# Pairing the two 64-row strips of attention products, and remainders padded to 96 rows, in a two-block transformer kernel

### What is the reference?

```python
ada = silu(c) @ W_ada + b_ada                       # shift, scale, gate, twice
h = layernorm(x) * (1 + scale_msa) + shift_msa
q, k, v = split(h @ W_qkv + b_qkv)                  # block 1: no bias
x = x + gate_msa * (softmax(q @ k.T / 3) @ v @ W_proj + b_proj)    # per head
h = layernorm(x) * (1 + scale_mlp) + shift_mlp
x = x + gate_mlp * (act(h @ W_fc1 + b_fc1) @ W_fc2 + b_fc2)        # gelu, then silu
```

### Which lines change?

Five edits.

1. **Padding.** `w_qkv_r` and `hT_r` have 96 rows (SR) in place of 17, zeros in the added weight rows; the products L1124 and L1131 thus run over 96 rows. DVE clears the weight tile first, and SP waits for that before it loads W_qkv. `acol` and `agate` keep 17 rows, but do all products of 128 rows first and then all of 17.
2. **Pairs.** The units u and u+1 of `max` and `scores`, which hold an even and an odd head, are one PE step with two banks: their products are issued alternately, even strip, odd strip, after both banks are free. The planner takes two banks for such a step.
3. **Masks.** The mask product over 128 rows becomes products over 64 rows, in the strip of the unit's heads, first of queries 0 to 63 (all 128 columns of the diagonal tile) and then of queries 64 to 127 (64 columns only, the others would add zeros). POOL makes their operands `half_id` and `half_mask` after its other fills.
4. **Planner.** It charges 100 ns when PE goes between a strip product, a `pv` and anything else (`SWITCH`), prefers to stay (`STICK`), and has other values in `HOLD`, `CALM` and `HASTE`; so the order of all engines is new.
5. **Fills first.** DVE fills its constants before it waits for the conditioning vector; POOL drops one early mask tile and waits for the first `hn` before its later fills.

```diff
-HOLD = {"attend": 4, "max": 4, "shift": 2}
-OTHERS, CALM = 3, 5
+HOLD = {"attend": 5, "max": 4, "shift": 2}
+OTHERS, CALM = 3, 4
+PAIRED = ("max", "scores")
+SWITCH, STICK = 100, 2000
...
-        w_qkv_r = [sb(f"w_qkv_r{l}", [R + 1, 3 * C]) for l in range(L)]
+        w_qkv_r = [sb(f"w_qkv_r{l}", [SR, 3 * C]) for l in range(L)]
...
-        hT_r = sb("hT_r", [R + 1, T])
+        hT_r = sb("hT_r", [SR, T])
...
+            sp.wait_ge(qkv_cleared, 1)
             sp.dma_start(w_qkv[0][:, :], w[0:P, :]).then_inc(qkv_in[0], 16)
...
+            nc.vector.memset(w_qkv_r[0][:, :], 0.0).then_inc(qkv_cleared, 1)
             nc.vector.memset(cond_r[:, 3, :], 1.0)
-            dve.wait_ge(cond_in, 32)
-            nc.vector.tensor_scalar(cond[:, 1, :], cond[:, 0, :], 0.5, None, ALU.mult)
-            nc.vector.tensor_scalar(cond_r[0:R, 1, :], cond_r[0:R, 0, :], 0.5, None, ALU.mult).then_inc(silu_ready, 1)
...
             nc.vector.memset(aT_r[:, :], 1.0).then_inc(outputs_filled, 1)
 
+            dve.wait_ge(cond_in, 32)
+            nc.vector.tensor_scalar(cond[:, 1, :], cond[:, 0, :], 0.5, None, ALU.mult)
+            nc.vector.tensor_scalar(cond_r[0:R, 1, :], cond_r[0:R, 0, :], 0.5, None, ALU.mult).then_inc(silu_ready, 1)
...
-                    for k in range(2):
-                        pe.wait_ge(ada_in[l][0 if l else k], 48)
-                        c0 = (3 * k + GA) * C
-                        o = bank[:, k * C:(k + 1) * C]
-                        nc.tensor.matmul(o, cond_w[:, b, :], w_ada[l][:, c0:c0 + C], start=True, stop=False)
-                        ins = nc.tensor.matmul(o, cond_wr[:, b, :], w_ada_r[l][:, c0:c0 + C], start=False, stop=True)
+                    for w, c in ((w_ada[l], cond_w), (w_ada_r[l], cond_wr)):
+                        for k in range(2):
+                            pe.wait_ge(ada_in[l][0 if l else k], 48)
+                            c0 = (3 * k + GA) * C
+                            ins = nc.tensor.matmul(bank[:, k * C:(k + 1) * C], c[:, b, :], w[:, c0:c0 + C],
+                                                   start=(c is cond_w and k == 0), stop=(c is cond_wr and k == 1))
...
+                    for i in range(n):
+                        for v, heads, o in units:
+                            rows, pair = strip(heads[i])[0], strip(heads[i])[3]
+                            ins = nc.tensor.matmul(o[:, i * w:(i + 1) * w], QS[b][rows, h // 2 + pair, qt * P:(qt + 1) * P],
+                                                   KS[b][rows, h // 2 + pair, 0:w], start=(i == 0), stop=(l == 0))
...
+                        for i in range(2):
+                            for v, heads, o in units:
+                                rows = strip(heads[0])[2]
+                                o = o[:, 0:n * w].rearrange("p (j k) -> p j k", j=n)[:, :, w - P + i * SLOT:w]
+                                ins = nc.tensor.matmul(o, half_id[rows, i, :], half_mask[rows, i, 0:n, i * SLOT:P],
+                                                       start=False, stop=(i == 1))
```

### What does the profiler show before the change?

One profiled execution on the slowest core, in us unless ns is written; L12 is line 12 of the kernel. 1 busy time (PEld: TensorE's weight loads), 2 busy tenths in 40 slices (PEclk: granted clock), 3 DMA queues, 4 the chain that ended last, 5 costly groups with the idle time before them and its releaser, 6 DMA issues.

```text
span 360.0 us, 6221 instructions
## 1 busy us (share of the span) xinstructions
PE 326.9 (91%) x2212; PEld 166.1 (46%) x2212; DVE 219.9 (61%) x493; ACT 201.1 (56%) x412; POOL 98.2 (27%) x208
## 2 busy tenths in 40 slices
PE   0599999999999999889999999899999999888776
PEld 0446855334243253453423455474445344445666
DVE  6415293476588898778357588848242576754373
ACT  1242030462967968946567767917415676677152
POOL 6458000285800001001180013014471133221000
PEclk9999999999999999989989999989985999999969
DMA  6710000000000000000000000000000000000101
GB/s 159 206 34 1 2 0 3 0 1 2 0 2 0 2 1 3 0 2 0 0 3 0 3 2 0 3 0 2 1 2 0 2 2 2 2 0 2 33 3 33
DMA packets 5522, 4.58 MB, mean 13 GB/s; under 512 B 698, under 2 KB 5057, under 8 KB 5492
## 3 DMA queue, kind: packets, MB, share of 16 engines
q1 hardware_dynamic: 5492, 4.18, 4.2%
HBM read 3.59 MB, written 0.59 MB: 12 GB/s over the span
## 4 chain that ended last, share of the span: by engine, by line
PE 78%; ACT 11%; DVE 5%; issue 4%; DMA 0%; POOL 0%; ACTq 0%; SPq 0%; DVEq 0%
PE OB L1206 14%; PE PB L1165 10%; PE PB L1185 9%; PE PB L1151 8%; PE PB L1248 6%; ACT probs L855 4%; PE PB L1124 4%; PE PB L1123 4%; PE PB L1173 3%; PE PB L1213 3%; PE PB L1130 2%; PE PB L1131 2%; PE PB L1114 2%; ACT xh L890 2%; PE PB L1105 2%
## 5 line engine op out<-in xcount | busy, mean ns | idle before, releaser
L1024 DVE TENSOR_REDUCE negm<-PB 128x1 f32<-128x512 f32 (+2 forms) x224 | 132.8, 645 | 55.1 <-PE PB L1173 29.0
L855 ACT ACTIVATE probs<-PB 128x512 f32<-128x512 f32 (+1 forms) x224 | 112.0, 577 | 48.1 <-PE PB L1185 32.7
L1206 PE MATMUL OB<-probs,V 128*10 128x512 f32 (+3 forms) x512 | 60.6, 548 | 2.2 <-POOL probs L776 1.1
L1185 PE MATMUL PB<-QS,KS 56*128 56x512 bf16 (+3 forms) x256 | 57.0, 358 | 4.9 <-ACT probs L855 2.6
L1165 PE MATMUL PB<-KS,QS 54*128 54x512 bf16 (+3 forms) x256 | 60.2, 370 | 1.1 <-DVE negm L1024 0.4
L776 POOL TENSOR_SCALAR_AFFINE_SELECT probs<-probs 128x512 f32<-128x512 f32 x32 | 20.5, 642 | 73.3 <-ACT probs L855 73.2
L1185 PEld LDWEIGHTS PB<-QS,KS 56*128 56x128 bf16 x256 | 14.6, 95 | 48.4 <-issue 28.7
L1151 PE MATMUL PB<-identb,rowsT 128*128 128x128 bf16 x384 | 34.5, 247 | 0.4 <-ACT xh L890 0.3
L1151 PEld LDWEIGHTS PB<-identb,rowsT 128*128 128x128 bf16 x384 | 26.9, 111 | 12.9 <-issue 10.2
L1165 PEld LDWEIGHTS PB<-KS,QS 54*128 54x128 bf16 x256 | 15.7, 95 | 35.4 <-issue 23.6
L844 ACT COPY QS<-PB 128x512 uint32<-128x512 uint32 x31 | 18.2, 586 | 21.5 <-PE PB L1151 21.1
(11 more groups left out here) (118 smaller groups left out, 455.1 us busy)
## 6 DMA issues: line engine op xcount, KB each, us to landing
X<-in_x SPq DMA_DIRECT2D x2, 288.0 KB, 3.6
out<-X SPq DMA_DIRECT2D x4, 144.0 KB, 1.9
xh<-in_L_cond_W_ada SPq DMA_DIRECT2D x2, 216.0 KB
xh<-in_L_cond_Wa SPq DMA_DIRECT2D x1, 432.0 KB
at<-in_L_cond_W_fc SPq DMA_DIRECT2D x1, 288.0 KB
xh<-in_L_cond_W SPq DMA_DIRECT2D x1, 288.0 KB
w_fc<-in_L_cond_W_fc SPq DMA_DIRECT2D x1, 288.0 KB
w_fc<-in_L_cond_W SPq DMA_DIRECT2D x1, 288.0 KB
```

The source lines that it names most:

```text
L855: nc.scalar.activation(probs[:, kt % 2, heads_of(heads), q0:T], bank_of(item)[:, 0:n * (T - q0)].rearrange("p (j q) -> p j q", j=n), ACT.E ...
L1024: nc.vector.tensor_reduce(negm[:, g % 2, qt, heads_of(heads)], bank[:, 0:n * w].rearrange("p (j k) -> p j k", j=n), AX.X, ALU.max, negate= ...
L1185: ins = nc.tensor.matmul(bank[:, i * w:(i + 1) * w], KS[b][rows, h // 2 + pair, kt * P:(kt + 1) * P], QS[b][rows, h // 2 + pair, q0:T], st ...
L1206: ins = nc.tensor.matmul(OB[CT * j:CT * j + VW, q0:T], V[b][:, kt, h + j, :], probs[:, kt % 2, j, q0:T], start=(kt == 0), stop=(kt == NT - 1))
```

### How fast was the old version?

| | |
|---|---|
| median of 3 runs | 359.89 us (359.69 to 363.69) |
| the profiled execution | 361.75 us, of which the span from first to last instruction is 360.0 us |
| PE busy | 326.9 us (91%), 2212 matmuls |
| DVE busy | 219.9 us (61%) |
| ACT busy | 201.1 us (56%) |
| POOL busy | 98.2 us (27%) |
| mean granted TensorE clock | 0.957 of full |

### What was predicted before the run?

PE was taken to set the pace, priced by distances between starts. Savings of 15 us up to 68 us, 23 later and 4 from the clock took 42 from 361.75, giving 319.8, as a median 318 us; range 303 to 338.

### Did it help?

New time over old: 0.8445, so faster.

The changed kernel takes **305.89 us** (median of 4 runs, 304.33 to 306.43), the kernel before 361.79 us in the same comparison: ratio 0.8445, interval 0.8366 to 0.8523. The forecast was 318 us, in a range of 303 to 338. The profiled execution of the changed kernel took 304.33 us, of which the span is 302.3 us. Executions of one kernel differ by some per cent, the longer ones often with a lower mean clock (pairs_alone: 0.927 at 354.88 us, 0.951 at 347.02), so all ratios are of the faster executions alone, while medians are of all.

What follows compares the result with a forecast made beforehand.

Steps and rivals of the forecast that it cites:

- A, padding: q, k and v products: padded remainders save 0.38 us each, 0.55 in the first stretch; 13.5 us, bounds 0 and 16.
- The third rival: q, k and v products: padding does nothing because each same-row load stays exposed; 329 us, chance 0.05.
- B, conditioning: Gate and `acol` products: fewer changes between 128 and 17 rows save 0.6 and 0.3 us each; 3.5 us.
- C, fewer changes of kind: PE's order: changes of kind fall from 428 to 241, 103 counted here at 0.10 us; 10.3 us, floor half.
- D, pairs: Strip products: pairing 160 lone ones of 512 saves 80 slots, 11.8 us; taken as 14, ceiling twice 11.8.
- E, masks: Mask products: a pair's columns take 0.17 us instead of 0.22; 1.5 us, nothing if small products have a floor.
- F, the start: Kernel start: DVE's fills put first bring silu 3.3 us earlier, near 6.3 us; 0 if POOL holds the fills.
- What passes through: Up to 68 us 15 us count in full; of 31 us between 68 and 330, three quarters pass, 23 us.
- The clock: First stretch: a rise to 2.4 GHz in q, k and v products shortens the rest by 0 to 8 us; taken as 4.
- The fourth rival: Whole kernel: all PE savings pass and the clock rises at once; median 306 us, chance 0.14 for under 309.
- The second rival: Strip pairs: PE's waits for two banks cost 0.22 us each; median 374 us, chance 0.07 including a failed reordering.
- The first: 68 to 330 us: readers take over, half of 31 us passes, clock stays low; median 329 us, chance 0.22.

Runs made afterwards that it cites:

- pairs_alone: Changed kernel with 17-row remainders, late fills, 128-row masks, the planner's old numbers and no charge, so mainly the strip pairs remain: 347.13 us, ratio 0.9553 to the kernel before.
- b_padded: Kernel before with remainder operands of 96 rows, the cleared weight tile and SP's wait for it: 337.95 us, ratio 0.9411.
- a_mask128: Changed kernel with block 1's masks again as two products of 128 rows per pair: 307.96 us, ratio 0.8603 to the kernel before.
- a_noswitch: Changed kernel with the planner's SWITCH and STICK both at 0, so a new order: 325.57 us, ratio 0.9066 to the kernel before.
- a_same_strip: Changed kernel with single heads paired 0 with 2 and 1 with 3, both products in the same strip: 320.74 us (314.38 to 325.28).
- a_oldhaste: Changed kernel with the planner's offsets table (HASTE) of the kernel before: 321.58 us, ratio 0.885 to the kernel before.
- a_warm: Changed kernel with added products of constants, results unused, while PE waits at the start: 304.43 us, ratio 0.8508 to the kernel before.
- a_one_bank: Changed kernel in which PE waits for a pair's second bank only before that bank's first product: 304.18 us, ratio 0.851 to the kernel before.
- a_rows17: Changed kernel with remainder operands w_qkv_r and hT_r back at 17 rows, same order: 322.08 us, ratio 0.8973 to the kernel before.
- b_warm: Kernel before with added products of constants, results unused, while PE waits at the start: 358.82 us, ratio 0.9827.
- b_fills_first: Kernel before with DVE's fills ahead of its scaling of the conditioning vector, nothing else: 358.45 us, ratio 0.9929.

### Why was the prediction right, and where it was low?

**What bounds the kernel** held: PE, with a price that is the distance between starts. Its busy time in the middle fell by 41.5 us, and the middle got 35.8 us shorter, 86% of that.

**A, padding.** Right in size: 0.97 and 1.92 us a tile against 0.98 and 1.96. Its upper bound, 16 us, is 15.2 by its own terms (24 x 0.38 + 8 x 0.76). At 2.4 GHz a padded product of 144 columns takes 0.12 us and one of 288 columns 0.24, a quarter of the tile: twice the columns, twice the time, so nothing is left over for a load. So the rule weighed there (the Trainium skill, TensorE: Matmul & The Clock Gate, section The mechanism), that a load overlaps a running product only when their row groups differ, fails here for float32 products of 128 and 96 rows; the measurement decides. The same section also lets a load go ahead when it targets the background weight buffer, and no run here shows whether that is the way it went. The third rival falls. What A lacked is its effect on the clock, some 11 us in b_padded.

**B, conditioning.** An `agate` takes 38.29 - 36.91 = 1.38 us in the changed kernel, at 2.4 GHz:

```profile
36.91 0.76 PE L1146 MATMUL PB<-xh,cond_w 128*128 128x144 f32 x4
37.60 0.75 PE L1146 MATMUL PB<-U,cond_wr 17*128 17x144 f32 x4
38.29 0.39 PE L1212 MATMUL PB<-KS,QS 54*128 54x512 bf16 x2
```

3.10 us before. The 2.5 us forecast is its price at 1.2 GHz. The kernel before has one more gate product at 2.4 GHz, and it takes 79.69 - 77.92 = 1.77 us:

```profile
77.92 0.51 PE L1105 MATMUL PB<-xh,cond_w 128*128 128x144 f32 x2
...
79.69 1.05 PE L1206 MATMUL OB<-probs,V 128*10 128x512 f32 x8
```

So the edit gives 0.39 us, four changes of 0.10, and the clock the other 1.3 of the 1.7 us. Part of the first stretch's gain is also work that moved: before, three gate products lie ahead of the first `scores` product, after only two. No run tried B alone.

**C, fewer changes of kind.** The count was right (428 and 241 in the traces). As a price it can be checked in a_mask128: 61 changes and 1.5 us of columns are 7.6 us, and PE's busy time rose by 8.2, of which the clock may have up to 1.7. But the prediction priced the planner's charge by its changes alone. a_noswitch puts back 23 of them and costs 20 us. The order's other effect, on PE's waits for the readers, stood in no term.

**D, pairs.** Right: there are 95 pairs more (248 against 153). D counted 160 lone products of the old order and took 14 us, since others would be split by banks. The traces have 206 products without a partner before (391 columns on average) and 16 after (240 columns), and half of the difference is 16 us at 0.43 ns a column. a_same_strip shows the mechanism: 19.4 us more for 132 pairs less.

**E, masks.** Right in size, 0.32 to 0.17 us; with the changes that C holds, 2 to 4 us.

**F, start.** Right: silu at 6.17 us against 6.3 forecast, and q and k at 13.15 (by 14.5 forecast).

**What passes through.** Three quarters was low. PE's terms for the middle were 31 us. By the clock records, and the lengths up to 72 us, the middle stood at the lower level for 29 us before (67.1 to 72.1, then 154 to 157, 181 to 185, 233 to 236 and 267 to 280) and for 7 after, worth at most 11 us. 41.5 - 11 = 30.5 us of work is near the 31. The readers took less than assumed: 5.7 us of new idle time, where a quarter of 31 is 8. DVE has 169.5 of 227 us, 75%, the share worked out for the case that all passes. It passed with a table of offsets made for this order; with the old one, a_oldhaste, the middle is 242 us.

**The clock** is the mis-sized term: 4 us, from 0 to 8, in the first stretch only. By lengths and records the kernel before ran at the lower level for some 88 us (14.9 to 72, 154 to 157, 181 to 185, 233 to 236, 267 to 280 and 342 to 348), the changed one for some 30 (10.3 to 18.8, 25.7 to 35.9, 190 to 193, 220 to 223 and 287 to 292); the 26 us in the expectation of a_warm are too few. Of this PE gets back at most half of 58 us. The profile's mean clock of the kernel before, 0.957, counts its first 72 us as full speed. In the first stretch the forecast was 15 + 4 = 19, and it was 22.5; the first exponential came at 45.0 us, before the forecast 50. In the middle no clock was priced, up to 11 us. The two misses are 3.5 and 12.8 us (35.8 less 23); with 0.6 us lost in the tail they make up the 15.7 us by which the sum fell short of the spans' difference (57.7). So the forecast was right on the parts and low on two shares.

The fourth rival (all passes, the clock rises at once) was given 306 us, and 305.89 was measured. That is in part luck. In the first stretch the clock rose only at 18.8 us and fell again at 25.7, in the middle 86% passed and not all, and the clock gained where this rival had nothing. Its sum of 54 us was 3.7 short of the spans' difference; the median of the changed kernel, 1.6 us above its profiled run where the forecast took off 1.9, made up for it.

**The second rival** (waiting for two banks) fell with a_one_bank, at some 0.02 us a pair. **The first** (readers take over) did not occur over the whole, though it did in the first stretch from 28 us on, without a loss.

**Do the parts add up?** Alone on the kernel before: padding 21, pairs 16, fills 2.6 us. With 16 for the table (a_oldhaste) and 2 for the masks this is 58 us, against 56 measured. The last two were taken off the changed kernel and not put on the other, and single undoings cost 16, 15, 20, 16 and 2 us, 69 together. So the edits share gains, and the closeness of 58 to 56 is no proof.

**Open.** How the gain of the order (a_noswitch, a_oldhaste) divides between waits and clock, since the one moves the other; where in the kernel pairs alone gain; which property of the old order let the clock fall at 267 us; and whether two banks ahead of time help the planner or only do no harm.

### What carries over to other kernels?

Pad a short remainder with zeros when products of full rows stand on each side (here 17 rows to 96, beside 128), and pair products of different strips even if PE must wait for a second bank, as long as that wait is far below what a pair saves (0.02 against 0.15 us here). Both are visible as distances between starts, before anything is run. When one engine gets faster, remake the order's tables too: the same five edits with the old table of offsets gave 16 us less, with more waits of PE for the readers and a lower clock. And where durations show TensorE at its lower level for a quarter of the span, price its rise as a term of its own, over the whole kernel.

### What did the hardware show?

- A float32 product of 17 rows next to one of 128 rows cost 0.40 us more than one of 96 rows with zeros (1.37 against 0.97 us for the two), though it has less to compute.
- Whether TensorE rose to 2.4 GHz depended on which products were issued, and not on idle time alone. The kernel before stayed at 1.2 GHz from 14.9 to 72 us with PE busy for 55.5 of the 56.8 us up to 71.7, its tiles of 128 and 17 rows among them. With these tiles padded and nothing else changed but the clearing of the weights, it rose at 20.7 us (b_padded); in the changed kernel it rose between 18.1 and 18.9 us, and with 17 rows there not before 43.5 us (a_rows17).
- A clock raised before the tiles did not last: b_warm held 2.4 GHz from 19.05 us and fell at 27.5 us, while only products of 128 and 17 rows ran. The padded kernels fell as well, at 27.6 us (b_padded) and 25.7 us (changed kernel), among products of two columns.
- The column of the granted clock says 1.00 where the trace has no record. It does so for 10 to 18 us of the changed kernel, where a product of 288 columns (two instructions) lasts 1.17 us and not 0.65; from 28 to 35 us it says 0.50, with the lengths.
- DVE's fills of 512 elements take 0.48 us beside POOL's fills, but its scaling of two columns waits for POOL's to end: 3.29 us before, 0.67 us once it comes late, 1.36 us in b_fills_first.
